# Edge attention: paired row-score banks, single column-score banks, other engines for copies, and the row maxima fetched ahead of the next stack

**Profiler page.** The page is one execution under the profiler, slowest core; times in us unless marked ns, Lnnn a source line. Parts: engine busy times, 40 slices in busy tenths (PEclk is TensorE's granted clock), DMA queues, the critical chain, the costliest instruction groups (busy, mean ns, idle before and its releaser), DMA issues. The chain is left out here.

```text
span 6258.0 us, 70757 instructions
## 1 busy us (share of the span) xinstructions
PE 4666.2 (75%) x16963; PEld 2065.6 (33%) x16963; DVE 4827.8 (77%) x4907; ACT 3976.3 (64%) x4557; POOL 3479.9 (56%) x1783
## 2 busy tenths in 40 slices
PE   8901646778877778877788877658946999999568
PEld 5600212233333333333333333343312333333423
DVE  6787659999999999999999999351236787775543
ACT  2212658888888888888888888234532565566334
POOL 4413449999999999999999999300010000000011
PEclk9999769999999999999999999859976999999589
DMA  3300553333333333233333232100002222221000
GB/s 64 57 31 37 194 190 107 111 115 104 111 102 113 115 112 104 100 113 113 114 104 116 98 112 99 57 0 4 0 27 68 66 73 64 69 69 36 0 14 16
DMA packets 196808, 500.15 MB, mean 80 GB/s; under 512 B 49847, under 2 KB 85840, under 8 KB 190872
## 3 DMA queue, kind: packets, MB, share of 16 engines
q1 hardware_dynamic: 185624, 482.07, 24.0%
q0 software_dynamic: 6272, 9.98, 1.3%
q10 hardware_dynamic: 4588, 4.59, 0.2%
HBM read 395.07 MB, written 101.47 MB: 79 GB/s over the span
## 5 line engine op out<-in xcount | busy, mean ns | idle before, releaser
L1214 POOL TENSOR_TENSOR scan_hg<-scan_h,scan_guard 128x1024 f32<-128x1024 f32 x768 | 1800.5, 2358 | 36.7 <-DVE scan_h L1295 6.6
L1295 DVE TENSOR_TENSOR_SCAN scan_h<-scan_decay,scan_ps_b 128x1024 f32<-128x1024 f32 x768 | 1751.6, 2281 | 25.9
L961 PE MATMUL scan_ps_y<-scan_ch,ident 128*128 128x512 f32 x3072 | 1508.0, 615 | 26.1 <-issue 14.3
L1221 POOL TENSOR_TENSOR scan_ch<-scan_hg,scan_c_rows 128x1024 f32<-128x1024 f32 x512 | 1207.6, 2359 | 0.0
L1188 ACT ACTIVATE scan_guard<-scan_after,scan_bias,scan_A 128x1024 f32<-128x1024 f32 x768 | 918.4, 1235 | 305.1 <-POOL scan_hg L1214 301.6
L931 PE MATMUL scan_ps_b<-scan_bc,scan_sel 96*128 96x512 bf16 x1536 | 475.9, 392 | 693.3 <-DVE scan_h L1295 626.5
L1289 DVE TENSOR_TENSOR scan_ps_b<-scan_du,scan_ps_b 128x1024 f32<-128x1024 f32 x768 | 926.3, 1206 | 7.5 <-PE scan_ps_b L931 5.0
L1182 ACT ACTIVATE scan_decay<-scan_delta,scan_A 128x1022 f32<-128x1022 f32 x768 | 829.2, 1138 | 81.3 <-DVE scan_h L1295 68.4
L2217 DVE TENSOR_REDUCE attn_peaks<-attn_ps_row 128x1 f32<-128x512 f32 x1024 | 656.6, 686 | 227.7 <-PE attn_ps_row L2062 210.5
L961 PEld LDWEIGHTS scan_ps_y<-scan_ch,ident 128*128 128x128 f32 x3072 | 603.0, 197 | 564.4 <-issue 462.9
L2187 ACT ACTIVATE attn_probs<-attn_ps_col 128x1024 f32<-128x1024 f32 x512 | 522.1, 1022 | 400.8 <-PE attn_ps_col L2072 400.7
(11 more groups left out here) (378 smaller groups left out, 6849.1 us busy)
## 6 DMA issues: line engine op xcount, KB each, us to landing
scan_c_rows<-scratch_c SPq DMA_DIRECT2D x512, 512.0 KB, 3.7
scratch_q<-attn_parts SPq DMA_DIRECT2D x96, 192.0 KB, 3.0
attn_qs<-scratch_q SPq DMA_DIRECT2D x32, 576.0 KB
attn_ks<-scratch_k SPq DMA_DIRECT2D x96, 192.0 KB
scratch_bc<-pre_parts SPq DMA_DIRECT2D x16, 576.0 KB
target<-in_L_attn_edge_index SPq DMA_DIRECT2D x32, 256.0 KB, 3.6
scratch_u<-pre_u SPq DMA_DIRECT2D x16, 512.0 KB, 2.7
scratch_gate<-pre_gate SPq DMA_DIRECT2D x16, 512.0 KB, 3.4
```

The source lines that it names most:

```text
L961: last = nc.tensor.matmul(ps_y[:, q, :], w["ident"][:], ch[n % LAG][:, q, :], start=n == 0, stop=n == DST - 1)
L1214: nc.gpsimd.tensor_tensor(hg_of(n)[:], h[n % H_RING][:], guard[n % RING][:], ALU.mult).then_inc(multiplied, 1)
L1221: nc.gpsimd.tensor_tensor(ch[n % LAG][:], hg_of(n)[:], c_rows[c_slot(n)][:], ALU.mult).then_inc(pool_weighted, 1)
L1295: vec.tensor_tensor_scan(h[n % H_RING][:].rearrange("p s t -> p (s t)"), decay[n % RING][:].rearrange("p s t -> p (s t)"), ps_b[n % 2][:]. ...
```

**Timings so far.**

| | before |
|---|---|
| median of 3 runs | 6262.62 us |
| lowest, highest | 6255.85, 6273.11 us |
| profiled execution, its span | 6259.83 us, 6258.0 us |
| first to last row-score matmul (32 sequences) | 4735.4 to 5736.3 us |
| busy share of TensorE, 5000 to 5700 us | 94 to 96% in each 100 us |
| VectorE, ScalarE, GpSimd, same stretch | 76 to 81%, 58 to 62%, 0% |
| granted TensorE clock, same stretch | 0.92 to 0.97 |

**Computes.**

```python
q, k, v = x @ Wq + bq, x @ Wk + bk, x @ Wv + bv        # (32, 512, 64) each, 8 heads of 8
scores = jnp.einsum('bihd,bjhd->bhij', q, k) / jnp.sqrt(hd)
col_bias = jnp.zeros((H, N)).at[:, edge_tgt].set((edge_attr @ We + be).T)
scores = scores + col_bias[None, :, None, :]
attn = jax.nn.softmax(scores, axis=-1)
out = jnp.einsum('bhij,bjhd->bihd', attn, v).reshape(B, N, D)
return out @ Wo + bo                                   # added to the residual H
```

**Patch.** Row scores go to pairs of banks: two matmuls, then one maximum over 128x2x512. Column scores go to single banks: one matmul, then one exponential of 128x512. The transposed maxima move from step 5 to step 1, the turned tokens from step 1 to step 3, and the q/k projection from step 3 to step 5. The copies of `xT`, `oT` and the values go from VectorE to ScalarE, and the two subtractions that make the third parts go to GpSimd. SyncE stores and fetches the maxima before the stack of the next sequence, and waits for them to land after it. The context lines of the diff are cut.

```diff
-        ps_row = s.banks("ps_row", [P, L])
-        ps_col = s.banks("ps_col", [P, 2, L])
+        ps_row = s.banks("ps_row", [P, 2, L])
+        ps_col = s.banks("ps_col", [P, L])
...
-        ROWS, COLS = HEADS * C, HEADS * C // 2
+        ROWS, COLS = HEADS * C, HEADS * C
...
             def slot(i, k):
...
+                if live(i, k - 1):
+                    m = (k - 1) % UNROLL
+                    wait(sp, pk_low, through(i, k - 1))
+                    sp.dma_start(peak_scr.rearrange("a (r p) -> r a p", p=P), peak_parts[:]).then_inc(peak_stored, 16)
+                    wait(sp, peak_stored, through(i, k - 1) * 16)
+                    sp.dma_start(qs[m][PEAK:STACK, :, :].rearrange("a h t -> a (h t)"), peak_scr).then_inc(peak_in[m], 16)
+                    sp.sem_inc(passed, 1)
...
-                    wait(sp, pk_low, through(i, k - 1))
-                    sp.dma_start(peak_scr.rearrange("a (r p) -> r a p", p=P), peak_parts[:]).then_inc(peak_stored, 16)
-                    wait(sp, peak_stored, through(i, k - 1) * 16)
-                    sp.dma_start(qs[m][PEAK:STACK, :, :].rearrange("a h t -> a (h t)"), peak_scr).then_inc(peak_in[m], 16)
...
-                wait(pe, row_maxed, before(i, k) * ROWS + (n - 1))
-                h, c = n // C, n % C
-                nc.tensor.matmul(ps_row[n % 2][:], qs[m][0:PEAK, h, c * P:(c + 1) * P], ks[m][0:PEAK, h, :],
-                                 start=True, stop=True).then_inc(row_scored, 1)
+                wait(pe, row_maxed, before(i, k) * STEPS + (n - 1))
+                h, c = n // 2, n % 2 * 2
+                for j in range(2):
+                    last = nc.tensor.matmul(ps_row[n % 2][:, j, :], qs[m][0:PEAK, h, (c + j) * P:(c + j + 1) * P],
+                                            ks[m][0:PEAK, h, :], start=True, stop=True)
+                last.then_inc(row_scored, 1)
...
             def col_item(i, k, n):
...
-                h, c = n // 2, n % 2 * 2
-                for j in range(2):
-                    last = nc.tensor.matmul(ps_col[n % 2][:, j, :], ks[m][:, h, (c + j) * P:(c + j + 1) * P],
-                                            qs[m][:, h, :], start=True, stop=True)
-                last.then_inc(col_scored, 1)
+                h, c = n // C, n % C
+                nc.tensor.matmul(ps_col[n % 2][:], ks[m][:, h, c * P:(c + 1) * P], qs[m][:, h, :],
+                                 start=True, stop=True).then_inc(col_scored, 1)
...
             def weigh(i, k, quad, c):
...
             def slot(i, k):
...
-                        row_item(i, k, step * 2)
-                        row_item(i, k, step * 2 + 1)
+                        row_item(i, k, step)
...
-                        col_item(i, k - 2, step)
+                        col_item(i, k - 2, step * 2)
+                        col_item(i, k - 2, step * 2 + 1)
                     if step % 2 == 0:
...
-                    if step == 1 and live(i, k + 1):
+                    if step == 1 and live(i, k - 1):
+                        wait(pe, row_maxed, through(i, k - 1) * STEPS)
+                        wait(pe, v_copied, through(i, k))
+                        wait(pe, added, before(i, k - 3))
+                        pe.sem_inc(passed, 1)
+                        nc.tensor.transpose(ps_m[0:ROWS, 0:P], peaks[(k - 1) % UNROLL][:], w["ident"][:]).then_inc(pk_done, 1)
+                    if step == 3 and live(i, k + 1):
...
+                        wait(pe, pk_rest, through(i, k - 1))
+                        wait(pe, v_copied, through(i, k))
...
-                    if step == 3 and live(i, k + 1):
+                    if step == 5 and live(i, k + 1):
...
-                    if step == 5 and live(i, k - 1):
-                        wait(pe, row_maxed, through(i, k - 1) * ROWS)
-                        wait(pe, added, before(i, k - 3))
+                    if step == 7 and live(i, k - 3):
...
-                        pe.sem_inc(passed, 1)
-                        nc.tensor.transpose(ps_m[0:ROWS, 0:P], peaks[(k - 1) % UNROLL][:], w["ident"][:]).then_inc(pk_done, 1)
-                    if step == 7 and live(i, k - 3):
...
             def slot(i, k):
...
+                    if step == 2 and live(i, k - 1):
+                        wait(act, pk_done, through(i, k - 1))
+                        wait(act, peak_stored, before(i, k - 1) * 16)
+                        nc.scalar.activation(peak_parts[:, 0, :], ps_m[0:ROWS, 0:P], ACT.Copy, scale=-1.0).then_inc(pk_high, 1)
                     if step == 4 and live(i, k + 1):
+                        wait(act, turned, through(i, k + 1))
+                        wait(act, v_done, before(i, k + 1))
+                        nc.scalar.activation(xT[0:D, :], ps_m[0:D, :], ACT.Copy).then_inc(x_copied, 1)
+                    if step == 6 and live(i, k + 1):
...
-                    if step == 6 and live(i, k - 1):
-                        wait(act, pk_done, through(i, k - 1))
-                        wait(act, peak_stored, before(i, k - 1) * 16)
-                        nc.scalar.activation(peak_parts[:, 0, :], ps_m[0:ROWS, 0:P], ACT.Copy, scale=-1.0).then_inc(pk_high, 1)
+                    if step == 10 and live(i, k + 1):
+                        wait(act, v_done, through(i, k + 1))
+                        wait(act, o_done, before(i, k - 2) * 2)
+                        nc.scalar.activation(values[(k + 1) % UNROLL][:, :, :, 0:HD],
+                                             ps_m[:, 0:C * D].rearrange("p (c h x) -> p c h x", c=C, x=HD),
+                                             ACT.Copy).then_inc(v_copied, 1)
+                    if step == 14 and live(i, k - 3):
+                        wait(act, n_turned, through(i, k - 3))
+                        wait(act, out_done, before(i, k - 3))
+                        nc.scalar.activation(oT[0:D, :], ps_m[0:D, :], ACT.Copy).then_inc(n_copied, 1)
                     if step == 7 and live(i, k - 3):
...
                     if step == 15 and live(i, k - 2):
...
-                        n, h, c = step, step // 2 % QUAD, step % 2 * 2
-                        quad = n // (COLS // 2)
-                        wait(act, col_scored, before(i, k - 2) * COLS + n + 1)
-                        if n % (COLS // 2) == 0:
-                            wait(act, o_done, before(i, k - 2) * 2 + quad - 1)
-                        nc.scalar.activation(probs[quad][:, h, c:c + 2, :], ps_col[n % 2][:], ACT.Exp).then_inc(powered, 1)
-                    if step == 5 and live(i, k + 1):
+                        for n in (step * 2, step * 2 + 1):
+                            h, c = n // C % QUAD, n % C
+                            quad = n // (COLS // 2)
+                            wait(act, col_scored, before(i, k - 2) * COLS + n + 1)
+                            if n % (COLS // 2) == 0:
+                                wait(act, o_done, before(i, k - 2) * 2 + quad - 1)
+                            nc.scalar.activation(probs[quad][:, h, c, :], ps_col[n % 2][:], ACT.Exp).then_inc(powered, 1)
+                    if step == 3 and live(i, k - 1):
+                        wait(act, pk_rest, through(i, k - 1))
+                        nc.scalar.activation(peak_parts[:, 1, :], peak_rest[:], ACT.Copy).then_inc(pk_mid, 1)
+                    if step == 7 and live(i, k + 1):
...
-                    if step == 7 and live(i, k - 1):
-                        wait(act, pk_rest, through(i, k - 1))
-                        nc.scalar.activation(peak_parts[:, 1, :], peak_rest[:], ACT.Copy).then_inc(pk_mid, 1)
...
+
+        @block.gpsimd
+        def _(pool):
+            def slot(i, k):
+                if live(i, k - 1):
+                    wait(pool, pk_mid, through(i, k - 1))
+                    nc.gpsimd.tensor_tensor(peak_parts[:, 2, :], peak_rest[:], peak_parts[:, 1, :],
+                                            ALU.subtract).then_inc(pk_low, 1)
+                if live(i, k + 1):
+                    wait(pool, qk_mid, through(i, k + 1))
+                    nc.gpsimd.tensor_tensor(parts[:, 2, :], rest[:], parts[:, 1, :], ALU.subtract).then_inc(qk_low, 1)
+
+            pipe.run(pool, slot)
...
         @block.vector
         def _(vec):
...
             def slot(i, k):
...
-                        for n in (step * 2, step * 2 + 1):
-                            wait(vec, row_scored, before(i, k) * ROWS + n + 1)
-                            if n == 0:
-                                wait(vec, pk_done, before(i, k - 3))
-                            vec.tensor_reduce(peaks[k % UNROLL][:, n:n + 1], ps_row[n % 2][:], AX.X,
-                                              ALU.max).then_inc(row_maxed, 1)
+                        wait(vec, row_scored, before(i, k) * STEPS + step + 1)
+                        if step == 0:
+                            wait(vec, pk_done, before(i, k - 3))
+                        vec.tensor_reduce(peaks[k % UNROLL][:, step * 2:step * 2 + 2], ps_row[step % 2][:], AX.X,
```

(32 more changed lines are left out.)

**Effect.** New time over old: 1.0109, so slower.

The changed kernel takes 6331.18 us (median of 4 runs, 6323.47 to 6336.81) against 6261.21 us before in the same comparison. The ratio is 1.0109, with a 95% interval of 1.0094 to 1.0125: slower by about 70 us.

The account below looks back on a forecast made before the run. The prediction took the stack chain of 29.9 us a sequence to bound the changed kernel; half clock adds 2 to 4 us, giving about 32 to 33 against 31.3, over 32 sequences +20 to +60 us: 6295 us, between 6215 and 6345.

Parts of the forecast that it names:

- the direction: Whole kernel: slower at chance 0.5, against faster 0.3 and within 0.3% 0.2.
- TensorE sets the pace of the attention stretch: Attention stretch before the change: TensorE limits it, at 31.3 us a sequence, and small waits cost more than their length.
- TensorE's own work falls to about 27 us: TensorE, each sequence: 29.7 us less the 0.86 us wait and some 2 us of gaps, roughly 27 us.
- the change removes the wait for the maxima and puts a wait for the stack of almost 3 us in its place: TensorE at each slot's start: the 0.86 us maxima wait goes; done after 27 us, it waits almost 3 us.
- the chain is 29.9 us at full clock: Stack's path from slot start to landing: 9.1 + 6.4 + 0.4 + 14.0 = 29.9 us, the least a sequence can take.
- the half clock costs 2 to 4 us a sequence: TensorE before the q/k matmul: half clock for 4 to 8 us after the wait lengthens the chain by 2 to 4 us.
- The sum: Each sequence: chain of 29.9 us plus the half clock's cost, about 32 to 33 us against 31.3.
- the middle of the forecast: Whole kernel: 6295 us, within an expected +20 to +60 us over 32 sequences.
- its range: Whole kernel: between 6215 and 6345 us.
- VectorE gives up about 5 us a sequence: VectorE, each sequence: about 5 us of work passes to ScalarE and GpSimd, which had room.

**Why the prediction had the direction right and the size wrong.**

**The main cause.** A sequence passes through a chain: TensorE projects the queries and keys of the next sequence, they are split in parts, stored to DRAM and fetched back as the stack. TensorE needs that stack to begin the next sequence; in the kernel before, it needs the maxima fetched behind the stack. In both kernels this chain sets the time of a sequence, and not TensorE's work; for the kernel before that is read from its trace, where TensorE still waits 0.86 us in the quickest sequence. The change makes TensorE's own work shorter and leaves the chain. The freed time becomes idle time in one piece, 2.5 us a sequence instead of 1.1. Each such wait of the changed kernel between 5000 and 5700 us was followed by TensorE at 1.2 GHz, mostly for 9.5 to 10.5 us: 170.5 of the 700 us instead of 75. That is the part of a sequence which leads to the next projection, so the chain itself gets longer: 13.5 us from the first row score to the projection in the profiled sequence, against 9.5 us (5149.01 to 5158.48) in a kernel whose idle time was filled. A sequence takes 2.1 us more on average (64.1 us over 31 intervals).

Three runs show it. With one copy of the q and k parts in place of three going through DRAM, and every compute instruction kept, the kernel took 6139.2 us, its sequences mostly 27.6 us. With 12 useless matmuls filling the idle time at the end of each sequence it took 6265.4 us instead of 6331.2, at a granted clock of 0.99 instead of 0.88. And the new banks alone, with the old order, took 6337.6 us.

**That TensorE sets the pace of the attention stretch: wrong as put.** It was busy 94 to 96% before, but the undisturbed 29.7 us of a sequence before are the chain: 5.9 from the landed maxima to the projection, 6.4 to the store, 14.0 to the landed stack, and 3.4 for the maxima behind it. The prediction used this chain only for the changed kernel.

**That TensorE's own work falls to about 27 us: right.** With one copy of the parts in the stack, where TensorE waited for no DMA, most sequences took 27.6 us at the full clock.

**That the change removes the wait for the maxima and puts a wait for the stack of almost 3 us in its place: right.** The trace has 52.0 us in 21 waits, 2.5 us each, and none for the maxima.

**That the chain is 29.9 us at full clock: right.** With 12 added matmuls at the start of each sequence, most sequences took 30.2 us. The terms held too: 9.1 us estimated and 9.5 measured to the projection, 6.8 and 6.5 to the store, 14.0 and 14.1 to the landed stack.

**That the half clock costs 2 to 4 us a sequence: the term that was too small, and the step that failed.** The prediction took 4 to 8 us of half clock. In the profiled sequence it lasted 9.3 us (5125.68 to 5134.97) and put the projection at 13.5 us instead of the estimated 9.1: 4.4 us. The 6 us of half clock read from the kernel before were said to be a lower bound, yet the 4 to 8 us were built around them. Read on, the timeline of the kernel before has the first faster row scores (1.03 us a pair until then) only 9.1 us after the wait in question, which took 1.59 us and ended at 5232.71:

```profile
5241.78 0.77 PE L2062 MATMUL attn_ps_row<-attn_ks,attn_qs 75*128 75x512 bf16 x2
```

The sum then made it smaller still: 29.9 plus 2 to 4 is 31.9 to 33.9 us, but 32 to 33 went on, and the 6295 us stand for about 32.3, which leaves the half clock 2.4 us. Measured were 33.5 us a sequence between 5000 and 5700 us, 3.6 above the chain of 29.9. Over all sequences it came to 2.1 us more each than before, where the middle of the forecast had 1.0 to 1.2: 64 us in the row-score stretch instead of 33 to 37. The direction was right, but the prediction gave it no more than an even chance, and its range held gain and loss alike. The Trainium skill, page "TensorE: Matmul & The Clock Gate", section "HAM oscillation — how this bites in real kernels", describes the same pattern: a wait for a DMA in each tile lowers the clock, and each next tile starts slow. The trace agrees, with 0.50 for 9 us in the sequence shown. The waits of that case in the Trainium skill are about 3 to 5 us long; here waits of 2.0 to 3.7 us did it each time.

**What the sum left out: the end.** Where no row scores run, column scores in single banks wait for ScalarE. From the last row score to the last output projection the kernel took 58.0 us instead of 48.2; the banks alone gave 57.3, the new order alone 48.2. These 9.8 us stood at nothing in the prediction.

**That VectorE gives up about 5 us a sequence: too much, and without effect.** By busy time it gave up 24.8 - 21.6 = 3.2 us (555.28 us in 700 at 31.3 us a sequence, 450.61 in 700 at 33.5). Pairing the maxima gave little of it: two cost 1.28 us before and a pair 1.22, since back-to-back reductions overlap. VectorE was not the limit.

**The costs of the parts do not add up to that of the whole.** The banks alone cost 1.22%, the order alone 0.29%, the engines alone 0.30%, together 1.81%, and the change costs 1.09%. That the order gives back in the whole change what it costs alone is argued, not shown: it removes the 3.4 us of the maxima from the end of the chain, and pays about 3.6 us by its later projection (9.5 us to it instead of 5.9).

**What to carry to other kernels.**

When an engine is 95% busy and still waits once in every round for the same DMA, follow that DMA back round the loop before making the engine faster: add the terms of the chain and compare the sum with the period. If they agree, a faster engine only waits longer, and on TensorE a wait can cost more than its length: here one of 2.55 us was followed by a half clock that added 4.4 us to the chain. When a price is read from a stretch that ends before the effect does, read on to its end. Shorten the chain first (less data, an earlier start, one more sequence ahead; only less data was tried here); a smaller remedy is to fill the idle time.

**What the runs showed of the hardware that was not expected.**

- Added work made a kernel faster: 384 matmuls, 2.6 us of work a sequence, took the kernel from 6331.2 to 6265.4 us.
- With such matmuls at the start of each sequence, TensorE idled up to 5.95 us before them at the turn of the loop of four sequences, with no wait in the trace; the interval then took 37.6 to 41.9 us. With them before the turn, such stalls were 4.07 us at most and rarer. In the kernel with one copy of the parts in the stack and no filling, intervals at the turn are 27.9 to 28.1 us against 27.6. Why the added matmuls make the turn so much dearer stays open.
- The length of a wait for a DMA did not decide alone whether the clock fell. In the changed kernel all 21 waits of 2.0 to 3.7 us were followed by 1.2 GHz. In the kernel before, one of 1.10 us (at 5453.88) was followed by 10 us of it and one of 1.42 us (at 5331.70) by none; with the new order alone, one of 1.43 us was followed by 10 us and one of 1.80 us by none. What else decides stays open.
